# The order of the prologue's loads and small constant work in a four-layer kernel

### What is the reference?

```python
mu = seq.mean(-1, keepdims=True)
var = ((seq - mu) ** 2).mean(-1, keepdims=True)
h = (seq - mu) * jax.lax.rsqrt(var + EPS) * ln_g + ln_b
xz = h @ in_w
xs, z = jnp.split(xz, 2, axis=-1)
...
dA = jnp.exp(delta[..., None] * A)
dBx = delta[..., None] * Bm[:, :, None, :] * xc[..., None]
hstates = jax.lax.associative_scan(comb, (dA, dBx), axis=1)[1]
```

### Which lines change?

The identity gets a semaphore of its own. SyncE loads identity, first tokens, front-end weights and taps, and only then `keep`, the scan weights and the two choosing tables. VectorE makes the averaging and the centring matrix ahead of its other fills; the diagonals of the skip weights and the casts of the choosing tables move from before the first front end into it, to just ahead of the copy into `tap_line`. ScalarE's minus-exp of `a_log` moves into the front end too. TensorE waits for choosing tables and scan weights behind the first front end. No byte loaded and no arithmetic is added or dropped.

```diff
         def _(sp):
-            sp.dma_start(ident[:], g["ident"]).then_inc(consts_in, 16)
-            sp.dma_start(keep[:], g["keep"]).then_inc(consts_in, 16)
-
-            sp.dma_start(sel_raw[:], g["sel"]).then_inc(sel_in, 16)
-            sp.dma_start(hs[0:SPLIT, 0:4, :], g["sel2"].rearrange("k (a n) -> k a n", n=N)).then_inc(sel_in, 16)
-
-            sp.dma_start(scan_w[:], g["mamba_scan"]).then_inc(scan_w_in, 16)
+            sp.dma_start(ident[:], g["ident"]).then_inc(ident_in, 16)
...
             sp.dma_start(xa[:], chunk_of(source[0], 0, 0)).then_inc(x_in, 16)
             sp.dma_start(front_w[:], g["mamba_front"][0]).then_inc(front_w_in, 16)
             load_taps(0)
+            sp.dma_start(keep[:], g["keep"]).then_inc(consts_in, 16)
+            sp.dma_start(scan_w[:], g["mamba_scan"]).then_inc(scan_w_in, 16)
+            sp.dma_start(sel_raw[:], g["sel"]).then_inc(sel_in, 16)
+            sp.dma_start(hs[0:SPLIT, 0:4, :], g["sel2"].rearrange("k (a n) -> k a n", n=N)).then_inc(sel_in, 16)
             load_xa(1, 0, 0, 1)
             conv_weights.load(sp, conv_weights_in)
...
 # TensorE
                 for u in range(UNITS):
                     front_step(u, 0, 0, 0, 0)
+                pe.wait_ge(sel_ready, BEGUN + 2)
+                pe.wait_ge(scan_w_in, BEGUN + 16)
...
-            pe.wait_ge(consts_in, BEGUN + 32)
-            pe.wait_ge(sel_ready, BEGUN + 2)
+            pe.wait_ge(ident_in, BEGUN + 16)
             pe.wait_ge(centre_ready, BEGUN + 1)
             pe.wait_ge(fills_done, BEGUN + 1)
-            pe.wait_ge(scan_w_in, BEGUN + 16)
 # ScalarE
-                act.wait_ge(scan_w_in, BEGUN + 16)
-                fn(a_neg, a_neg, ACT.Exp).then_inc(a_exp, 1)
-                act.wait_ge(a_exp, BEGUN + 1)
-                fn(a_neg, a_neg, ACT.Copy, scale=-1.0).then_inc(a_ready, 1)
                 for u in range(UNITS):
                     front_step(u, 0, 0, 0, 0)
+                    if u == 10:
+                        act.wait_ge(scan_w_in, BEGUN + 16)
+                        fn(a_neg, a_neg, ACT.Exp).then_inc(a_exp, 1)
+                        act.wait_ge(a_exp, BEGUN + 1)
+                        fn(a_neg, a_neg, ACT.Copy, scale=-1.0).then_inc(a_ready, 1)
...
-            act.wait_ge(fills_done, BEGUN + 1)
+            act.wait_ge(fills_done, BEGUN + 2)
 # VectorE
-                dve.wait_ge(scan_w_in, BEGUN + 16)
-                skip_diagonals(0, None)
                 for u in range(UNITS):
                     front_step(u, 0, 0)
                     if u == 9:
+                        dve.wait_ge(scan_w_in, BEGUN + 16)
+                        skip_diagonals(0, None)
+                        dve.wait_ge(sel_in, BEGUN + 32)
+                        nc.vector.tensor_copy(sel[:].rearrange("k i s -> k (i s)"), sel_raw[:]).then_inc(sel_ready, 1)
+                        nc.vector.tensor_copy(sel2[:].rearrange("k s m -> k (s m)"),
+                                              hs[0:SPLIT, 0:4, :].rearrange("k a n -> k (a n)")).then_inc(sel_ready, 1)
+                        dve.wait_ge(consts_in, BEGUN + 16)
                         dve.wait_ge(conv_weights_in, BEGUN + 16 * conv_weights.loads)
...
             dve.sem_inc(h_ready, AHEAD)
+            nc.vector.memset(mean_w[:], 1.0 / CH).then_inc(fills_done, 1)
+            dve.wait_ge(ident_in, BEGUN + 16)
+            dve.wait_ge(fills_done, BEGUN + 1)
+            tt(centre_w[:], ident[0:CH, 0:CH], mean_w[:], ALU.subtract).then_inc(centre_ready, 1)
             nc.vector.memset(eps_c[:], EPS)
-            nc.vector.memset(tap_line, 0.0).then_inc(line_zero, 1)
             nc.vector.memset(ones_c[:], 1.0)
             nc.vector.memset(carry[:], 0.0)
             nc.vector.memset(hh[:], 0.0)
-            nc.vector.memset(dts[:], 1.0)
-            nc.vector.memset(mean_w[:], 1.0 / CH).then_inc(fills_done, 1)
-            dve.wait_ge(sel_in, BEGUN + 32)
-            (the two casts into sel and sel2, as above)
-            dve.wait_ge(consts_in, BEGUN + 32)
-            dve.wait_ge(fills_done, BEGUN + 1)
-            tt(centre_w[:], ident[0:CH, 0:CH], mean_w[:], ALU.subtract).then_inc(centre_ready, 1)
+            nc.vector.memset(dts[:], 1.0).then_inc(fills_done, 1)
+            nc.vector.memset(tap_line, 0.0).then_inc(line_zero, 1)
             steps(dve, start, chunk, drain)
```

More of the change, by code:

```diff
@@ L222, in mamba_stage @@
          b_ready, da_ready, dbx_ready, pool_dbx, h_ready, keep_set, carried, multiplied, summed,
-         skip_ready, y_gated, proj_ready, out_added, centre_ready,
+         skip_ready, y_gated, proj_ready, out_added, centre_ready, ident_in,
          conv_weights_in, line_zero, line_ready, line_stored) = [sem("m_" + n) for n in (
@@ L231, in mamba_stage @@
              "b_ready da_ready dbx_ready pool_dbx h_ready keep_set carried multiplied summed "
-             "skip_ready y_gated proj_ready out_added centre_ready "
+             "skip_ready y_gated proj_ready out_added centre_ready ident_in "
              "conv_weights_in line_zero line_ready line_stored").split()]
@@ L849, in _ @@
             nc.vector.memset(hh[:], 0.0)
-            nc.vector.memset(dts[:], 1.0)
-            nc.vector.memset(mean_w[:], 1.0 / CH).then_inc(fills_done, 1)
-            dve.wait_ge(sel_in, BEGUN + 32)
-            nc.vector.tensor_copy(sel[:].rearrange("k i s -> k (i s)"), sel_raw[:]).then_inc(sel_ready, 1)
-            nc.vector.tensor_copy(sel2[:].rearrange("k s m -> k (s m)"),
-                                  hs[0:SPLIT, 0:4, :].rearrange("k a n -> k (a n)")).then_inc(sel_ready, 1)
-            dve.wait_ge(consts_in, BEGUN + 32)
-            dve.wait_ge(fills_done, BEGUN + 1)
-            tt(centre_w[:], ident[0:CH, 0:CH], mean_w[:], ALU.subtract).then_inc(centre_ready, 1)
+            nc.vector.memset(dts[:], 1.0).then_inc(fills_done, 1)
+            nc.vector.memset(tap_line, 0.0).then_inc(line_zero, 1)
             steps(dve, start, chunk, drain)
```

### Where does the old version spend its time?

How to read it: one execution, slowest core, us unless ns; L and a number is a source line. 1 busy time by engine, 2 the same in 40 slices (tenths; PEclk the granted TensorE clock), 3 DMA queues, 4 the chain that set the end, 5 groups by cost and what they waited for, 6 DMA issues and landing times. The chain is left out here.

```text
span 3786.3 us, 47989 instructions
## 1 busy us (share of the span) xinstructions
PE 3268.6 (86%) x11285; PEld 1439.8 (38%) x11285; DVE 3062.0 (81%) x4490; ACT 2311.4 (61%) x3702; POOL 2970.3 (78%) x1638
## 2 busy tenths in 40 slices
PE   5999999899999998999989999999984569977776
PEld 1333333333333333333333333333331243446665
DVE  3989999999999989999999999998994402229996
ACT  4666666666666666666665666666651318856676
POOL 2999999999999998999999999999992000039995
PEclk8999999999999999999999999999997779989998
DMA  4666667766666666676676666666676782330001
GB/s 143 204 214 205 211 213 215 216 221 214 217 218 212 207 222 197 210 217 210 213 221 211 220 219 209 211 208 214 203 218 148 178 183 75 86 93 2 1 27 43
DMA packets 241114, 676.88 MB, mean 179 GB/s; under 512 B 119574, under 2 KB 120664, under 8 KB 189304
## 3 DMA queue, kind: packets, MB, share of 16 engines
q1 hardware_dynamic: 214744, 668.04, 57.6%
q10 hardware_dynamic: 26112, 6.30, 0.8%
HBM read 631.95 MB, written 42.29 MB: 178 GB/s over the span
## 5 line engine op out<-in xcount | busy, mean ns | idle before, releaser
L921 POOL TENSOR_TENSOR m_c_sb<-m_hs,m_c_sb 128x1024 f32<-128x1024 f32 x768 | 1795.4, 2359 | 145.1 <-DVE m_hs L822 94.3
L496 PE MATMUL m_y_ps<-m_c_sb,m_ident 128*128 128x512 f32 x3072 | 1520.9, 610 | 0.0
L822 DVE TENSOR_TENSOR_SCAN m_hs<-m_da,m_carry,m_b_ps 128x512 f32<-128x512 f32 x960 | 1191.0, 1261 | 5.6 <-DVE m_b_ps L807 4.5
L496 PEld LDWEIGHTS m_y_ps<-m_c_sb,m_ident 128*128 128x128 f32 x3072 | 595.7, 197 | 666.9 <-issue 603.8
L807 DVE TENSOR_TENSOR m_b_ps<-m_du,m_b_ps 128x512 f32<-128x512 f32 x960 | 645.1, 675 | 202.5 <-PE m_b_ps L510 200.4
L822 DVE TENSOR_TENSOR_SCAN m_hs<-m_b_ps,m_carry,m_inflow 128x512 f32<-128x512 f32 x576 | 727.0, 1262 | 4.1 <-issue 3.9
L890 POOL TENSOR_TENSOR m_inflow<-m_du,m_inflow 128x1024 f32<-128x1024 f32 x288 | 680.4, 2363 | 31.8 <-DMA m_inflow<-bc_rows 31.8
L697 ACT ACTIVATE m_da<-m_delta,m_scan_w 128x512 f32<-128x512 f32 x960 | 645.2, 710 | 2.2 <-DVE m_delta L760 0.2
L697 ACT ACTIVATE m_b_ps<-m_delta,m_scan_w 128x512 f32<-128x512 f32 x576 | 388.9, 682 | 332.2 <-DVE m_hs L822 332.2
L1904 POOL TENSOR_SCALAR t_hn<-t_tok,t_mv,t_r 128x96 f32<-128x96 f32 x256 | 181.4, 718 | 518.6 <-ACT t_r L1736 518.6
L510 PE MATMUL m_b_ps<-m_b_parts,m_sel 96*128 96x512 bf16 x960 | 380.4, 397 | 239.6 <-DVE m_hs L822 232.5
(11 more groups left out here) (182 smaller groups left out, 4031.8 us busy)
## 6 DMA issues: line engine op xcount, KB each, us to landing
m_c_sb<-bc_rows SPq DMA_DIRECT2D x256, 1024.0 KB, 4.7
m_c_sb<-bc_rows SPq DMA_DIRECT2D x256, 512.0 KB, 6.1
m_inflow<-bc_rows SPq DMA_DIRECT2D x192, 512.0 KB, 5.9
m_inflow<-bc_rows SPq DMA_DIRECT2D x192, 256.0 KB, 7.0
seq<-m_xr SPq DMA_DIRECT2D x32, 384.0 KB, 7.4
c_band<-band_dram SPq DMA_DIRECT2D x96, 112.0 KB, 3.7
m_xa<-in_x SPq DMA_DIRECT2D x16, 384.0 KB, 6.4
m_xr<-in_x SPq DMA_DIRECT2D x16, 384.0 KB, 5.8
```

What stands on the lines that cost most here:

```text
L496: last = mm(y_ps[:], ident[:], c_sb[:, QUAD * (q % C_RING) + slot, :], start=False, stop=(s == QUADS_T - 1 and slot == QUAD - 1))
L822: nc.vector.tensor_tensor_scan(hs[:, u % RING, :], factor, inflow_of, carry[:, u:u + 1], ALU.mult, ALU.add).then_inc(h_ready, 1)
L921: nc.gpsimd.tensor_tensor(c_sb[:, slot + i:slot + i + 2, :], hs[:, u % RING:u % RING + 2, :], c_sb[:, slot + i:slot + i + 2, :], ALU.mult) ...
```

### How long did it take before?

| what | value |
|---|---|
| time, median of 3 runs | 3786.5 us (3783.99 to 3790.86) |
| profiled execution: its time; its span | 3788.14 us; 3786.3 us |
| busy share of the span: TensorE, VectorE, GpSimd, ScalarE | 86%, 81%, 78%, 61% |
| the first of 40 slices (94.7 us), busy tenths: TensorE, VectorE, ScalarE, GpSimd | 5, 3, 4, 2 |
| granted TensorE clock, mean | 0.94 |

### Did it help?

About level: a run takes 0.15% less time than it did.

| | before | after |
|---|---|---|
| time, median of 20 runs each | 3786.47 us (3783.29 to 3793.74) | 3781.78 us (3777.59 to 3788.32) |
| ratio of the times | | 0.9985, 95% interval 0.9979 to 0.9992 |
| span of the profiled execution | 3786.3 us | 3779.3 us |
| first matmul starts | 18.07 us | 12.46 us |
| first scan of the loop starts | 67.33 us | 61.30 us |

Faster by 0.15%: the ratio, with its interval, makes it 5.7 us (3.0 to 8.0), the difference of the two medians 4.7 us. The busy times of the engines do not show it: VectorE was busy for 3061.3 us after and 3062.0 us before, TensorE for 3268.1 and 3268.6 us. The same work starts earlier.

What follows compares the result with a forecast made beforehand. The kernel's start was taken as bound by one serial chain from the first tokens' arrival to the scan loop; starting it 18.1 - 12.4 = 5.7 us earlier gives 3786.5 - 5.7 = 3780.8 us, range 3775.5 to 3786.

Steps and rivals of the forecast that it cites:

- What the chain waited for: At TensorE's first matmul: tokens come last, at 18.07 us, centring matrix at 16.62 us; both late, both moved by the change.
- The size of the lead: At the kernel's start: tokens issued at about 8.0 us, there at about 12.4 us, so the chain starts 5.7 us earlier.
- The 4.4 us: Estimated time from issue to landing of the first token load, with the front-end weights right behind it.
- the 3.4 us worked out for the second one: Landing time of the second token load in a quieter queue, from the two loads' median of 5.8 us.
- The moved work is free: VectorE's diagonals and casts (largest 1.22 us) fit before a copy that waited 3.31 us for later weights.
- The feared way to be slower: VectorE's wait for the last-queued table delays the tap line; loop some 5 us later, 3792 us; slower by over 0.2%: 0.06.
- The shift reaches the end in full: The loop behind the start should shift as a whole, by 5.7 us, to 3780.8 us.

### Why was the prediction right?

The main cause of the measured gain is that the front end of the very first step, a serial chain with nothing to hide behind, begins 5.61 us earlier: TensorE's first matmul starts at 12.46 us instead of 18.07 us. The whole kernel went from 3786.47 to 3781.78 us, a ratio of 0.9985 (0.9979 to 0.9992), which is 5.7 us (3.0 to 8.0). The prediction said 3780.8 us and 5.7 us. That the two figures for the gain agree to a tenth of a microsecond is luck, since the difference of the medians is 4.7 us; what the traces bear out is the size of the lead at the first matmul.

- **What the chain waited for.** The prediction read from the first matmul's idle time that the tokens came last (18.07 us) and the centring matrix shortly ahead of them (16.62 us), so both had to move. This holds. With the loads put back in their old order and everything else of the change kept, the kernel took 3785.96 us against 3786.2 us, with the centring matrix done at 9.4 us and the first matmul at 17.47 us. With the loads' new order alone, it took 3788.27 us against 3786.2 us: the matrix now came last, and the first matmul started at 19.71 us. Neither half alone shows a gain; together they gain all. The wait for the tokens had hidden a wait for the matrix that ended only 1.45 us sooner, and the new order of the loads pushes that hidden one back, because VectorE makes the matrix behind the casts of the 768 KB choosing table, which goes to the end of the queue.

- **The size of the lead.** The prediction had the tokens issued at 8.0 us and landing 4.4 us later, at 12.4 us; they were issued at 7.74 us and the matmul started 4.72 us later, at 12.46 us. The two small misses, 0.26 us and 0.32 us, nearly cancel, and that is luck. The 4.4 us were a choice between the 8.2 us that the first token load had taken behind five others and the 3.4 us worked out for the second one; no row gave them. It turned out near: in the two kernels that held the tokens back behind small loads, so that the large loads ahead were done, the first matmul started 4.19 and 4.34 us after the tokens' issue.

- **The moved work is free.** The prediction put VectorE's diagonals and casts into a gap ahead of the tap-line copy, which waits for later weights. They run from 25.41 to about 27.3 us, the weights land at about 28.3 us, and the copy starts at 28.41 us. ScalarE's two moved instructions (0.28 us each, from 31.68 us) stand in a stretch where it then waits 9.66 us for TensorE. The feared way to be slower, the choosing table at the end of the queue holding back the tap line, did not come about: the table lands at 19.2 us and its cast, which stands behind the normalising, begins at 26.08 us, a margin of nearly 7 us.

- **The shift reaches the end in full.** The prediction only assumed it. With the token load of the kernel before held back behind sixty small loads, the first matmul started 100.2 us late, and the kernel took 99.4 us longer (94.3 to 104.9): 0.99 for one (0.94 to 1.05). In the pair of profiles the lead was 5.61 us at the first matmul, 6.03 us at the first scan and 6.9 us at the last store; the part beyond 6 us is within what one execution differs from another.

What was not settled: which parts of the engines' half are needed (the early matrix, TensorE's later waits for the choosing tables and scan weights, the casts' new place), since no run takes them apart; whether the loads' order alone is slower (its interval, 0.9998 to 1.0016, holds no change), and how far single profiles can be trusted for the last microsecond.

### What carries over to other kernels?

A prologue that nothing overlaps is worth its full length at the end, here 0.99 us for each us over a delay of 100 us, although TensorE is busy for 86% of the span; so find what the first real instruction waits for last, and what stands directly behind that wait. When two inputs are late by nearly the same, moving the later one alone can gain no more than the gap between them (here 1.45 us), and loses even that if its way forward is paid by the other (here the first matmul came 1.64 us later). Once the gain to be had is a tenth of a per cent, the timeline of the start settles what the total time hardly can.

### What did the runs show of the hardware?

TensorE's pace doubles in the middle of the first front end, at a moment that differs from kernel to kernel. The weight loads of the projection matmuls, in the kernel after the change:

```profile
34.62 0.33 PEld L433 LDWEIGHTS m_front<-m_hh,m_x_taps 96*128 96x128 f32 x1 [0.52 <-issue]
35.47 0.27 PEld L433 LDWEIGHTS m_front<-m_hh,m_x_taps 96*128 96x128 f32 x1 [0.52 <-issue]
35.98 0.19 PEld L433 LDWEIGHTS m_front<-m_hh,m_x_taps 96*128 96x128 f32 x1 [0.24 <-issue]
36.42 0.19 PEld L433 LDWEIGHTS m_front<-m_hh,m_x_taps 96*128 96x128 f32 x1 [0.24 <-issue]
```

They follow each other at 0.85 us up to 35.47 us and at 0.43 us from 35.98 us on, a factor of two, as from the lower to the higher of the clock's two levels (1.2 and 2.4 GHz), with the engine busy back to back since 31.92 us. That it is the clock is read from the pace alone: the granted clock does not show it, since the profile gives 1.00 for the stretch from 34 to 50 us, after as before.

The same sixteen matmuls in four kernels, the one before, the one after, the one with the loads back in the old order and the rest of the change kept, and the one with the new order of the loads alone:

```profile
37.46 9.63 PE L435 MATMUL m_front<-m_hh,m_x_taps 96*128 96x512 f32 x16 [1.21 <-ACT m_zr L593]
31.92 8.95 PE L433 MATMUL m_front<-m_hh,m_x_taps 96*128 96x512 f32 x16 [1.21 <-ACT m_zr L591]
36.93 10.54 PE L435 MATMUL m_front<-m_hh,m_x_taps 96*128 96x512 f32 x16 [1.21 <-ACT m_zr L593]
39.10 10.45 PE L433 MATMUL m_front<-m_hh,m_x_taps 96*128 96x512 f32 x16 [1.20 <-ACT m_zr L591]
```

The way from the first matmul to the first scan was 49.26, 48.84, 50.23 and 50.08 us in them. Between before and after, the lead was 5.54 us where this group starts, 6.22 us behind it and 6.03 us at the first scan: the group gave 0.68 us, and the later matmuls that prepare delta took a part back (1.37 instead of 1.13 us). In the same way the kernel with the loads back in the old order, whose first matmul started 0.6 us sooner than before, lost that lead here (10.54 against 9.63 us). There is one profile of each kernel, so it stays open whether the moment belongs to the kernel or to the execution.

A chain of sixty loads of 17 KB, each issued when the one ahead had landed, took 1.67 us for each of the last fifty (from 30.46 us to the tokens' issue at 113.93 us). The Trainium skill, "DMA: Bandwidth & Descriptors", section "Anatomy of one DMA — SWDGE (gpsimd) path", gives about 2.0 us of fixed cost for a load issued from GpSimd. These were issued by SyncE and took a little less.
